# Cross attention and a ternary FFN on one core: x read transposed for the scores, the layer norm folded into Wq and the exponential, one PSUM bank moved from the hidden transposes to the values

## Chip, core and metric

The kernel runs on one core of a Trainium2 chip. The metric is device time in microseconds (us) of one execution, lower is better. Engines: PE is TensorE (matmuls and transposes), DVE is VectorE, ACT is ScalarE, POOL is GpSimd, SP is SyncE, which here only issues DMAs.

## Reference

64 batches of 128 tokens by 128 features. Cut to what matters:

```
h = layernorm(x)                              # eps 1e-5, no gain
q, k, v = h @ Wq, ctx @ Wk, ctx @ Wv          # 16 heads of 64; 77 keys, ctx has 96 features
p = softmax(q k^T / 8)                        # per head, [128 tokens, 77 keys]
x = x + (p v) @ Wo + bo
h = layernorm(x)
act_quant(a): s = 127 / max(|a|) per row; round(a s) / s
weight_quant(w): ternary, scale mean|w|
x = x + bitlinear(silu(bitlinear(h, Wg)) * bitlinear(h, Wu), Wd)    # hidden 512
```

## The kernel before

The weights are joined ahead of the loop: A = Wk Wq^T and W' = Wv Wo per head. For every group of four batches and every head, G = A ctx^T ([128, 4 x 77]) is made one group ahead, and the scores of a batch are xn^T by G for all 16 heads at once (1232 columns in three PSUM banks, six, six and four heads, L1044). The values ctx W' of eight batches are made in 20 fills of 512 columns (L978), go to DRAM and come back in the layout that the product with the probabilities needs. G, scores and values are each three fp32r matmuls: leading part by leading part, and the two cross terms with the rest (`_hi`, `_lo`).

`step(i)` is written once for each engine and run for i = 0 to 67. It is a pipeline over batches: in step i the scores and the softmax are those of batch i; the transposes of the probabilities and the product with the values (`project`, L1029) those of batch i-1; the second norm, the rounding to whole numbers (`x2_*`), gate and up those of batch i-2; the hidden activation (`h_*`) that of batch i-3; transposes of the rounded hidden row (`transpose_h`), `make_down` and `add_down` those of batch i-4. The order of the work on each engine is the order of the calls at the end of its `step`; engines wait for each other by counting semaphores.

Names that come back below: `s_max` (L767, row maxima, DVE), `s_shift` (L772, score minus maximum into `prob`, SBUF), `exp_scores` (L543, ACT), `s_sum`, `s_reciprocal`, `probabilities` (L416, POOL, times the reciprocal), `split_next_g` (L408, POOL, the rest part of G), `h_round` (L715, DVE), `add_down` (L802, DVE). In an odd step three values are filled, in an even one two. In the second and third step of a group DVE also takes the statistics of x two groups on (`stats_pair`).

x reaches the scores in these steps: POOL centres and scales four batches (L373, L379); PE transposes one batch in each step (L912) into the third score bank; ACT copies the leading part (L484), DVE subtracts for the rest (L648), and the next scores wait for it (L1046). The eight banks: three for scores (later in the step also y, the transpose of x2 and that of xn), one for G, one for values, `free_ps[0]` for probability transposes and gate, `free_ps[1]` for probability transposes and up, `free_ps[2]` for the hidden transposes and down.

Of the kernel before, what the change touches and what calls it, by code (L numbers as in the profile page):

```python
# [15 lines left out]
HIDDEN = 512  # L16
# [26 lines left out]
FIRST_FILLS = ((0, 8), (8, 12), (12, 15))  # L43

FIRST_BANKS = (3, 0, 2, 3, 0, 2, 3, 0, 2, 3, 2, 3, 2, 3, 2)
# [16 lines left out]

def v_bank(n):
    return FIRST_BANKS[n] if n < len(FIRST_BANKS) else 3

# [14 lines left out]
def has_next(i):  # L80
    return i < BATCHES - 1


# [8 lines left out]

def steps(step):
    for i in range(BATCHES + LAG):
        step(i, i % TURN, i // GROUP, i // TURN)


def build(nc, x_d, ctx_d, wq_d, wk_d, wv_d, wo_d, bo_d, wf_d, vp_d, out_d):
    with ExitStack() as stack:
# [25 lines left out]
        xn = sb("xn", [128, 2, GROUP, DIM])  # L125
# [12 lines left out]
        xt_hi = sb("xt_hi", [128, 2, TOKENS], F32R)  # L138
        xt_lo = sb("xt_lo", [128, 2, TOKENS], F32R)
# [57 lines left out]
        x_loaded = [sem("x_loaded0"), sem("x_loaded1")]  # L197
        ctx_loaded = [sem("ctx_loaded0"), sem("ctx_loaded1")]
# [5 lines left out]

        a_ready = sem("a_ready")
# [17 lines left out]
        xnt_ready = sem("xnt_ready")  # L223
# [46 lines left out]
        xc_done = sem("xc_done")  # L270
        xn_done = sem("xn_done")
# [10 lines left out]
        def _(sp):  # L282
            def load_x(g, p):
                sp.dma_start(x_in[:, p, :, :], x_d[:, bass.ds(g * GROUP, GROUP), :]).then_inc(x_loaded[p], 16)

# [29 lines left out]
            for half in range(2):  # L315
# [3 lines left out]
                if half == 0:  # L319
                    load_ctx(0, 0)  # L320
            load_x(0, 0)
# [33 lines left out]
        def _(pool):  # L355
# [17 lines left out]
            def norm_center(g, p):  # L373
                pool.wait_ge(mv1_done, g * GROUP + GROUP)
                pool.tensor_tensor(xn[:, p, :, :], x_in[:, p, :, :],
                                   mv1[:, p, :, 0:1].broadcast_to([128, GROUP, DIM]), ALU.subtract)\
                    .then_inc(xc_done, 1)

            def norm_scale(g, p):  # L379
                pool.wait_ge(rstd1_done, g + 1)  # L380
                pool.wait_ge(xc_done, g + 1)
                pool.tensor_tensor(xn[:, p, :, :], xn[:, p, :, :],
                                   rstd1[:, p, :].unsqueeze(2).broadcast_to([128, GROUP, DIM]), ALU.mult)\
                    .then_inc(xn_done, 1)
# [14 lines left out]
            norm_center(0, 0)  # L399
            norm_scale(0, 0)  # L400
# [4 lines left out]
            def step(i, j, g, turn):  # L405
# [49 lines left out]
                second_scales()  # L455
                split_next_g(1)
                hidden_scale()
                split_next_g(2)
                probabilities(0, 0, 12)
                split_next_g(3)  # L460
                probabilities(1, 12, HEADS)
                if next_group(i):
                    if k == 0:
                        norm_rstd(g + 1, 1 - p)
                    elif k == 1:
                        norm_center(g + 1, 1 - p)
                    elif k == 2:
                        norm_scale(g + 1, 1 - p)
                        if next_group(i + GROUP):
                            ctx_lo_part(g + 2, p)  # L470
                    elif k == 3:
                        if i >= GROUP:
                            pool.wait_ge(y_added, i - 3)
                        add_bias(1 - p)

# [3 lines left out]
        def _(act):  # L479
# [4 lines left out]
            def xt_lead(b, use, q):  # L484
                act.wait_ge(xnt_ready, b + 1)
                act.activation(xt_hi[:, q, :], use, ACT.Copy).then_inc(xt_hi_done, 1)
# [15 lines left out]
            def step(i, j, g, turn):  # L502
# [27 lines left out]
                def copy_early(n):  # L530
                    if n < len(early):
                        copy_v(*early[n])
# [671 lines left out]
```

## Time and profile before

| | |
|---|---|
| time, median of 3 | 691.05 us (690.58 to 691.52) |
| profiled execution | 689.52 us, its span 687.7 us |
| busy in the span | PE 95%, DVE 90%, ACT 81%, POOL 74% |
| mean granted PE clock | 0.987 of 2.4 GHz |
| DMA | 94.68 MB, queue q1 at 52.9% of 16 engines |

A profile gives each instruction with start and duration. Neighbours on one engine overlap a little in the rows: DVE starts its next instruction before the last one's record ends, and a matmul's end is modelled and reaches past the start of the next. So what an instruction costs its engine is read from one start to the next where nothing is waited for. The profiled execution is 1.53 us under the median. Of the gate matmuls (L1114) only one of 64 has a record on PE.

### The profile page before, as it was taken

The numbers are of one execution on the slowest core, as the hardware profiler recorded it, in microseconds if no ns is written. First come the engines' busy times: TensorE is split into PE (matmuls) and PEld (weight loads), VectorE is DVE, ScalarE is ACT, GpSimd is POOL, SyncE is SP. The second block draws the span as 40 slices with busy tenths as digits, with TensorE's granted clock in tenths as the row PEclk, the third lists the DMA queues.
The fourth block names the chain that finished last, engine by engine and source line by source line (L and its number), as shares of the span: only waits on it lengthen the run. The fifth ranks groups of instructions, "written<-read, shape, count | busy, mean of one in ns | idle before, by whom it ended". The sixth has DMA issues, their size and how long they took to land.

```text
span 687.7 us, 14930 instructions
## 1 busy us (share of the span) xinstructions
PE 652.4 (95%) x4539; PEld 565.7 (82%) x4602; DVE 619.8 (90%) x1697; ACT 553.8 (81%) x1322; POOL 509.2 (74%) x794
## 2 busy tenths in 40 slices
PE   8799999999999999999999999999999999999873
PEld 7588888888888888888888888888888888888652
DVE  4858999999989999998989999898999989899995
ACT  5768888888988888898888889888888988888653
POOL 3268787788778778878877887887797788778440
PEclk9989999999999999999999999999999999999996
DMA  6365656555465644656555554655456575455410
GB/s 202 107 164 136 155 133 159 130 141 161 107 172 134 153 132 123 159 129 172 133 145 130 136 159 123 178 135 142 129 129 158 127 184 133 113 136 142 137 53 15
DMA packets 169998, 94.68 MB, mean 138 GB/s; under 512 B 5568, under 2 KB 165184, under 8 KB 169920
## 3 DMA queue, kind: packets, MB, share of 16 engines
q1 hardware_dynamic: 169920, 93.73, 52.9%
q8 instruction: 38, 0.62, 0.4%
q14 instruction: 40, 0.33, 0.2%
HBM read 49.14 MB, written 44.56 MB: 136 GB/s over the span
## 4 chain that ended last, share of the span: by engine, by line
PE 48%; DVE 21%; POOL 18%; issue 7%; ACT 4%; DMA 1%; DVEq 0%; another core or an unknown queue 0%; SPq 0%; POOLq 0%; ACTq 0%
PE score_ps L1040 11%; POOL prob L420 8%; POOL g_lo L413 6%; PE free_ps L1024 6%; DVE prob L777 4%; PE score_ps L1066 4%; PE score_ps L1062 3%; PE g_ps L918 3%; PE score_ps L1063 3%; DVE rowsum L781 3%; PE v_ps L990 3%; PE g_ps L920 3%; PE g_ps L919 3%; PE v_ps L991 2%; PE v_ps L992 2%
## 5 line engine op out<-in xcount | busy, mean ns | idle before, releaser
L413 POOL TENSOR_TENSOR g_lo<-g_full,g_hi 128x308 fp32r<-128x308 f32 x240 | 195.6, 815 | 74.2 <-ACT g_full L519 73.2
L420 POOL TENSOR_TENSOR prob<-prob,rowrcp 128x924 f32<-128x924 f32 (+1 forms) x128 | 160.2, 1252 | 6.5 <-DVE rowrcp L786 6.4
L1040 PE MATMUL score_ps<-vp,prob_t 128*128 128x128 f32 (+1 forms) x1280 | 153.7, 275 | 1.6 <-DVE prob L777 1.6
L1040 PEld LDWEIGHTS score_ps<-vp,prob_t 128*128 128x128 f32 (+1 forms) x1280 | 147.9, 192 | 2.4 <-DVE prob L777 2.4
L495 ACT ACTIVATE g_hi<-g_ps 128x308 fp32r<-128x308 f32 x244 | 106.9, 438 | 11.2 <-PE g_ps L920 5.4
L770 DVE TENSOR_REDUCE rowmax<-score_ps 128x12 f32<-128x924 f32 (+1 forms) x128 | 96.0, 791 | 14.6 <-PE score_ps L1066 14.5
L562 ACT ACTIVATE ht<-free_ps 128x512 bf16<-128x512 bf16 x64 | 38.2, 597 | 85.3 <-PE free_ps L1087 85.3
L519 ACT ACTIVATE g_full<-g_ps 128x308 f32<-128x308 f32 x240 | 106.2, 442 | 0.0
L781 DVE TENSOR_REDUCE rowsum<-prob 128x12 f32<-128x924 f32 (+1 forms) x128 | 95.3, 785 | 11.7 <-ACT prob L547 11.6
L777 DVE TENSOR_TENSOR prob<-score_ps,rowmax 128x924 f32<-128x924 f32 (+1 forms) x128 | 100.7, 788 | 0.0
L918 PE MATMUL g_ps<-ctx_hi,at_hi 96*128 96x308 f32 x244 | 96.0, 393 | 4.9 <-ACT g_full L519 3.8
L527 ACT ACTIVATE vst<-v_ps 122x512 f32<-122x512 f32 (+1 forms) x151 | 94.8, 628 | 5.7 <-PE v_ps L992 5.5
L511 ACT ACTIVATE prob_t<-free_ps 128x512 f32<-128x512 f32 (+1 forms) x192 | 95.9, 534 | 3.4 <-PE free_ps L1024 3.0
L547 ACT ACTIVATE prob<-prob 128x924 f32<-128x924 f32 (+1 forms) x128 | 96.0, 750 | 1.3 <-DVE prob L777 1.0
L1024 PE MATMUL free_ps<-ident,prob 128*128 128x128 f32 (+1 forms) x640 | 94.3, 278 | 2.7 <-ACT prob_t L511 1.4
L1024 PEld LDWEIGHTS free_ps<-ident,prob 128*128 128x128 f32 (+1 forms) x640 | 69.9, 139 | 19.1 <-issue 5.9
L1062 PE MATMUL score_ps<-g_hi,xt_hi 128*128 128x462 f32 (+1 forms) x192 | 72.0, 375 | 6.4 <-DVE xt_lo L650 6.2
L990 PE MATMUL v_ps<-wp_hi,ctx_hi 96*122 96x512 f32 (+1 forms) x151 | 74.4, 493 | 0.1
L919 PE MATMUL g_ps<-ctx_lo,at_hi 96*128 96x308 f32 x244 | 74.4, 305 | 0.0
L920 PE MATMUL g_ps<-ctx_hi,at_lo 96*128 96x308 f32 x244 | 73.9, 303 | 0.0
L1066 PE MATMUL score_ps<-g_lo,xt_hi 128*128 128x462 f32 (+1 forms) x192 | 68.7, 358 | 1.5
L1063 PE MATMUL score_ps<-g_hi,xt_lo 128*128 128x462 f32 (+1 forms) x192 | 67.1, 350 | 0.0
(117 smaller groups left out, 1432.2 us busy)
## 6 DMA issues: line engine op xcount, KB each, us to landing
vp<-vp_dram SPq DMA_DIRECT2D x64, 576.0 KB, 5.2
vp_dram<-vst SPq DMA_DIRECT2D x64, 308.0 KB
vp_dram<-vst SPq DMA_DIRECT2D x32, 256.0 KB
vp_dram<-vst SPq DMA_DIRECT2D x32, 180.0 KB
x_in<-x_dram SPq DMA_DIRECT2D x16, 256.0 KB, 4.9
vp_dram<-vst SPq DMA_DIRECT2D x32, 128.0 KB
out_dram<-out_sb SPq DMA_DIRECT2D x16, 256.0 KB, 4.8
vp<-vp_dram SPq DMA_DIRECT2D x64, 40.0 KB, 5.1
```

Source lines behind the costliest of these rows:

```text
L413: pool.tensor_tensor(lo, g_full[:, n % 2, :].rearrange("p (b k) -> p b k", b=GROUP), hi.bitcast(F32), ALU.subtract).then_inc(g_split, 1)
L420: pool.tensor_tensor(part, part, rowrcp[:, j % 2, h0:h1].unsqueeze(2) .broadcast_to([128, h1 - h0, KEYS]), ALU.mult).then_inc(p_ready, 1)
L495: act.activation(g_hi[:, p, :, h * KEYS:(h + 1) * KEYS], bank_[:, 0:GCOLS] .rearrange("p (b k) -> p b k", b=GROUP), ACT.Copy).then_inc(g_h ...
L519: act.activation(g_full[:, n % 2, :], g_ps[:, 0:GCOLS], ACT.Copy).then_inc(g_copied, 1)
L547: act.activation(part, part, ACT.Exp).then_inc(exp_done, 1)
L770: dve.tensor_reduce(out=mx, in_=ps, axis=AX.X, op=ALU.max).then_inc(max_done, 1)
L777: dve.tensor_tensor(pr, ps, mx_b, ALU.subtract).then_inc(s_shifted, 1)
L781: dve.tensor_reduce(out=rowsum[:, q, h0:h1], in_=prob[:, q, h0:h1, :], axis=AX.X, op=ALU.add).then_inc(sum_done, 1)
L918: pe.matmul(out, at_hi[:, h, :], hi, start=True, stop=False)
L1024: last = pe.transpose(PT_BANK[n][0:P_ROWS[c], (c - c0) * TOKENS:(c - c0 + 1) * TOKENS], prob[:, 1 - q, :, :].rearrange("p h k -> p (h k)") ...
L1040: last = pe.matmul(y_ps, prob_t[0:P_ROWS[c], c, :], vp[0:P_ROWS[c], s, c, :], start=(c == 0), stop=(c == P_CHUNKS - 1))
L1066: last = pe.matmul(out, xt_hi[:, q, :], lo, start=False, stop=True)
```

## The change

- x is also given transposed, `xt`, and loaded by group (`load_xt`); ACT copies the leading part of 512 columns once a group, POOL subtracts for the rest. The transposes of xn, the per-batch copy on ACT and subtraction on DVE, and POOL's centring and scaling go.
- The mean is taken out of Wq: DVE sums and subtracts over the 128 features ahead of A (`center_wq`). The deviation multiplies inside the exponential: its `scale` is `rstd1` of the token.
- The hidden transposes go to the second half of `free_ps[0]`, beside the third chunk of probability transposes; down goes to the third score bank. `free_ps[2]` becomes a second bank for the values, in turn with `v_ps`. G keeps its one bank.
- With that the calls in `step` are in another order on PE, DVE, ACT and POOL, also in the first steps; PE's waits are set anew.

```diff
-FIRST_FILLS = ((0, 8), (8, 12), (12, 15))
+FIRST_FILLS = ((0, 7), (7, 12), (12, 15))
 def v_bank(n):
-    return FIRST_BANKS[n] if n < len(FIRST_BANKS) else 3
+    return FIRST_BANKS[n] if n < len(FIRST_BANKS) else 3 - n % 2
-        ht_ps, down_ps = free_ps[2], free_ps[2][:, 0:DIM]
-        y_ps, x2t_ps, xnt_ps = (score_ps[:, n, 0:TOKENS] for n in range(3))
+        ht_ps = free_ps[0][:, :].bitcast(BF16)[:, HIDDEN:2 * HIDDEN]
+        y_ps, x2t_ps, down_ps = (score_ps[:, n, 0:TOKENS] for n in range(3))
...
+            def load_xt(g):
+                sp.dma_start(xt_in[:, :, :], xt_d[:, bass.ds(g * GROUP, GROUP), :]).then_inc(xt_loaded, 16)
...
+            def xt_rest(g, p):
+                pool.wait_ge(xt_hi_done, g + 1)
+                pool.tensor_tensor(xt_lo[:, p, :, :], xt_in[:, :, :], xt_hi[:, p, :, :].bitcast(F32),
+                                   ALU.subtract).then_inc(xt_split, 1)
...
-                        act.activation(part, part, ACT.Exp).then_inc(exp_done, 1)
+                        act.activation(part, part, ACT.Exp, scale=rstd1[:, p, k:k + 1]).then_inc(exp_done, 1)
...
+            def center_wq(half):
+                hs = slice(half * HC, (half + 1) * HC)
+                dve.wait_ge(wq_loaded[half], 16)
+                dve.tensor_reduce(out=wq_sum[:, hs], in_=wq_raw[:, hs, :], axis=AX.X, op=ALU.add).then_inc(wq_summed, 1)
+                dve.wait_ge(wq_summed, half + 1)
+                dve.scalar_tensor_tensor(wq_raw[:, hs, :], wq_sum[:, hs].unsqueeze(2).broadcast_to([128, HC, DIM]),
+                                         -1.0 / DIM, wq_raw[:, hs, :], ALU.mult, ALU.add).then_inc(wq_centered, 1)
...
                 def make_down():
                     if runs(i - 4):
                         pe.wait_ge(ht_copied, i - 3)
+                        if runs(i - 2):
+                            pe.wait_ge(x2r_done, i - 1)
+                        if runs(i):
+                            pe.wait_ge(s_shifted, i * 2 + 2)
...
                 def make_scores():
-                        pe.wait_ge(xt_split, i + 1)
+                        pe.wait_ge(xt_split, g + 1)
+                        if runs(i - 5):
+                            pe.wait_ge(down_added, i - 4)
```

How the order moves, at the places that the prediction speaks of. On PE, from the transpose of x2 to up in a step with three values; `ident,x2r` is that transpose, `ident,xn` the one of xn, `tern,ht` is down, `tern,x2t` first gate, then up, and the triples with `ctx` are G (`at`) or values (`wp`). Before:

```order
L1076 MATMUL score_ps<-ident,x2r 128x128
L913 MATMUL score_ps<-ident,xn 128x128
L990 MATMUL v_ps<-wp_hi,ctx_hi 122x512
L991 MATMUL v_ps<-wp_lo,ctx_hi 122x512
L992 MATMUL v_ps<-wp_hi,ctx_lo 122x512
L1095 MATMUL free_ps<-tern,ht 128x128 x4
L1114 MATMUL free_ps<-tern,x2t 128x512
L918 MATMUL g_ps<-ctx_hi,at_hi 128x308
L919 MATMUL g_ps<-ctx_lo,at_hi 128x308
L920 MATMUL g_ps<-ctx_hi,at_lo 128x308
L1123 MATMUL free_ps<-tern,x2t 128x512
```

The same place of the change:

```order
L1103 MATMUL score_ps<-ident,x2r 128x128
L1001 MATMUL free_ps<-wp_hi,ctx_hi 122x512
L1002 MATMUL free_ps<-wp_lo,ctx_hi 122x512
L1003 MATMUL free_ps<-wp_hi,ctx_lo 122x512
L1130 MATMUL free_ps<-tern,x2t 128x512
L1001 MATMUL v_ps<-wp_hi,ctx_hi 122x512
L1002 MATMUL v_ps<-wp_lo,ctx_hi 122x512
L1003 MATMUL v_ps<-wp_hi,ctx_lo 122x512
L1115 MATMUL score_ps<-tern,ht 128x128 x4
L1141 MATMUL free_ps<-tern,x2t 128x512
```

The transpose of xn is gone, down has moved behind gate and, in a step with three values, behind the last of them, and G of this place now stands ahead of the transpose of x2.

On DVE, from the reciprocal of the first twelve heads to the next row maxima. Before:

```order
L786 RECIPROCAL rowrcp<-rowsum 128x12
L719 TENSOR_SCALAR hbuf<-hbuf,hscale 128x512
L799 TENSOR_TENSOR x<-score_ps,xb 128x128
L650 TENSOR_TENSOR xt_lo<-score_ps,xt_hi 128x128
L786 RECIPROCAL rowrcp<-rowsum 128x4
L810 SCALAR_TENSOR_TENSOR out_sb<-free_ps,ddeq,x 128x128
L723 BN_STATS bst<-x 128x6
L692 SCALAR_TENSOR_TENSOR hbuf<-hbuf,free_ps 128x512
L728 BN_AGGR mv<-bst 128x2
L698 SCALAR_TENSOR_TENSOR hbuf<-free_ps,hdeq,hbuf 128x512
L770 TENSOR_REDUCE rowmax<-score_ps 128x12
```

The same place of the change:

```order
L803 TENSOR_REDUCE rowsum<-prob 128x4
L808 RECIPROCAL rowrcp<-rowsum 128x4
L735 RECIPROCAL hscale<-hstep 128x1
L832 SCALAR_TENSOR_TENSOR out_sb<-score_ps,ddeq,x 128x128
L741 TENSOR_SCALAR hbuf<-hbuf,hscale 128x512
L714 SCALAR_TENSOR_TENSOR hbuf<-hbuf,free_ps 128x512
L745 BN_STATS bst<-x 128x6
L720 SCALAR_TENSOR_TENSOR hbuf<-free_ps,hdeq,hbuf 128x512
L750 BN_AGGR mv<-bst 128x2
L792 TENSOR_REDUCE rowmax<-score_ps 128x12
```

The subtraction for xt is gone, and `h_round` (first L719, then L741) has moved from right behind the first reciprocal to behind `add_down` (L810, then L832).

On POOL, around the scaling of the probabilities in a step without group work; `g_lo` is `split_next_g`. Before:

```order
L413 TENSOR_TENSOR g_lo<-g_full,g_hi 128x4x77
L420 TENSOR_TENSOR prob<-prob,rowrcp 128x924
L413 TENSOR_TENSOR g_lo<-g_full,g_hi 128x4x77
L420 TENSOR_TENSOR prob<-prob,rowrcp 128x308
L427 TENSOR_TENSOR rstd<-mv,eps 128x1
```

The same place of the change:

```order
L447 TENSOR_TENSOR fdeq<-wdeq,xstep 128x2
L450 TENSOR_TENSOR hdeq<-fdeq 128x1
L428 TENSOR_TENSOR prob<-prob,rowrcp 128x924
L428 TENSOR_TENSOR prob<-prob,rowrcp 128x308
L421 TENSOR_TENSOR g_lo<-g_full,g_hi 128x4x77
L459 TENSOR_TENSOR ddeq<-wdeq,hstep 128x1
```

The two scalings now follow each other, and the fourth G split of a step comes behind them.

## Rows read from the trace of the kernel before

**Rows 1.** The page: busy time, share of the span and instructions by engine.

```profile
PE 652.4 (95%) x4539; PEld 565.7 (82%) x4602; DVE 619.8 (90%) x1697; ACT 553.8 (81%) x1322; POOL 509.2 (74%) x794
```

**Rows 2.** Busy time in two stretches: PE, PEld, DVE, ACT, POOL, clock, DMA.

```profile
300.57:381.13 80.56, 79.26 (x558) 69.24 (x565) 75.49 (x210) 68.33 (x166) 64.93 (x101) 1.00 0.56 142
620.00:660.00 40.00, 35.24 (x250) 29.50 (x252) 38.90 (x104) 27.51 (x60) 23.92 (x39) 1.00 0.50 132
```

**Rows 3.** Timeline of DVE, row maxima: start, duration; idle before and its releaser.

```profile
27.38 1.50 DVE L770 TENSOR_REDUCE rowmax<-score_ps 128x12 f32<-128x924 f32 x2
38.60 1.51 DVE L770 TENSOR_REDUCE rowmax<-score_ps 128x12 f32<-128x924 f32 x2 [3.99 <-PE score_ps L1066]
...
58.45 1.50 DVE L770 TENSOR_REDUCE rowmax<-score_ps 128x12 f32<-128x924 f32 x2 [0.42 <-PE score_ps L1066]
...
631.68 1.50 DVE L770 TENSOR_REDUCE rowmax<-score_ps 128x12 f32<-128x924 f32 x2 [0.37 <-PE score_ps L1066]
640.62 1.50 DVE L770 TENSOR_REDUCE rowmax<-score_ps 128x12 f32<-128x924 f32 x2
```

**Rows 4.** Timeline of PE, 407 to 420 us.

```profile
407.00 0.30 PE L1076 MATMUL score_ps<-ident,x2r 128*128 128x128 f32 x1 [0.17 <-DVE x2r L753]
...
409.76 0.37 PE L1062 MATMUL score_ps<-g_hi,xt_hi 128*128 128x462 f32 x1
...
417.08 0.27 PE L1076 MATMUL score_ps<-ident,x2r 128*128 128x128 f32 x1
417.19 0.27 PE L913 MATMUL score_ps<-ident,xn 128*128 128x128 f32 x1
...
417.99 0.40 PE L1095 MATMUL free_ps<-tern,ht 128*128 128x128 bf16 x4
...
418.90 0.39 PE L1123 MATMUL free_ps<-tern,x2t 128*128 128x512 bf16 x1
419.63 0.47 PE L1062 MATMUL score_ps<-g_hi,xt_hi 128*128 128x462 f32 x1 [0.33 <-DVE xt_lo L650]
```

**Rows 5.** Timeline of DVE, 406 to 421 us, parts, and one row late.

```profile
406.50 0.35 DVE L753 TENSOR_SCALAR x2r<-score_ps,xscale 128x128 f32<-128x128 f32 x1
...
411.21 1.50 DVE L770 TENSOR_REDUCE rowmax<-score_ps 128x12 f32<-128x924 f32 x2 [0.17 <-PE score_ps L1066]
412.64 1.11 DVE L777 TENSOR_TENSOR prob<-score_ps,rowmax 128x924 f32<-128x924 f32 x1
413.66 0.67 DVE L703 TENSOR_REDUCE hmax<-hbuf 128x1 f32<-128x512 f32 x1
...
414.57 0.47 DVE L777 TENSOR_TENSOR prob<-score_ps,rowmax 128x308 f32<-128x308 f32 x1
...
415.47 0.47 DVE L642 BATCH_NORM_STATS2 bst<-x_in 128x6 f32<-128x128 f32 x2
...
416.68 1.49 DVE L781 TENSOR_REDUCE rowsum<-prob 128x12 f32<-128x924 f32 x2
418.08 0.22 DVE L786 RECIPROCAL rowrcp<-rowsum 128x12 f32<-128x12 f32 x1
418.22 0.95 DVE L719 TENSOR_SCALAR hbuf<-hbuf,hscale 128x512 f32<-128x512 f32 x1
...
419.58 0.31 DVE L810 SCALAR_TENSOR_TENSOR out_sb<-free_ps,ddeq,x 128x128 f32<-128x128 f32 x1
...
420.71 0.75 DVE L698 SCALAR_TENSOR_TENSOR hbuf<-free_ps,hdeq,hbuf 128x512 f32<-128x512 f32 x1
...
655.70 0.22 DVE L786 RECIPROCAL rowrcp<-rowsum 128x12 f32<-128x12 f32 x1
```

**Rows 6.** The instructions of L719 (`h_round`): duration ns least, median, most.

```profile
L719 DVE TENSOR_SCALAR hbuf<-hbuf,hscale x64: 411/417/959, 65.0 to 681.7; 128x512 f32<-128x512 f32 x64
```

**Rows 7.** Timeline of POOL, beside the long and short `h_round`, and late.

```profile
418.10 0.79 POOL L413 TENSOR_TENSOR g_lo<-g_full,g_hi 128x308 fp32r<-128x308 f32 x1 [1.18 <-ACT g_full L519]
...
656.00 2.50 POOL L420 TENSOR_TENSOR prob<-prob,rowrcp 128x924 f32<-128x924 f32 x2 [1.51 <-DVE rowrcp L786]
```

More of the change, by code:

```diff
@@ L60, in v_last, with load_at @@
     return max(c for c in range(V_CHUNKS) if V_CUTS[c] < (j + 1) * KEYS)
+def load_at(i, j):
+    last = (v_last(j) + 1) * HC - 1
+    return last if i < TURN and any(f == last for f, _ in fills_at(i)) else None
 def v_bank(n):
-    return FIRST_BANKS[n] if n < len(FIRST_BANKS) else 3
+    return FIRST_BANKS[n] if n < len(FIRST_BANKS) else 3 - n % 2
 def v_bank_free(n):
@@ L688, in step @@
                 e, r = (j + 1) % 2, j % 2
+                hidden, second, scores = runs(i - 3), runs(i - 2), runs(i)
                 def h_silu():
@@ L811, in add_down @@
                                                  x1[:, b % GROUP, :], ALU.mult, ALU.add).then_inc(down_added, 1)
-                hidden, second, scores = runs(i - 3), runs(i - 2), runs(i)
+                if hidden:
+                    h_silu()
+                if i == 0:
+                    center_wq(0)
+                if i == 0:
+                    center_wq(1)
                 if i == 0:
                     split_at(0)
+                if second:
+                    x2_stats()
                 if i == 0:
@@ L892, in step @@
                 if scores:
-                    s_reciprocal(0, 0, 12)
+                    s_reciprocal(1, 12, HEADS)
+                if k in (1, 2) and next_group(i) and next_group(i + GROUP):
+                    stats_pair(g + 2, p, turn + 2, 2 * k - 2)
+                if hidden:
+                    h_scale()
+                add_down()
                 if hidden:
                     h_round()
-                add_y()
-                if has_next(i):
-                    split_xt(i + 1, xnt_ps, 1 - q)
-                if scores:
-                    s_reciprocal(1, 12, HEADS)
-                add_down()
             steps(step)
@@ L910, in _ @@
             pe.wait_ge(ident_ready, 2)
-            def transpose_xn(p, k, out):
-                pe.transpose(out, xn[:, p, k, :], ident[:, :]).then_inc(xnt_ready, 1)
             def make_g(bank_, p, h):
@@ L992, in make_v, with make_extra, transpose_h @@
                     pe.matmul(out, lo, whi, start=False, stop=True).then_inc(v_ready, 1)
-                def make_early(n):
-                    if n < len(early):
-                        make_v(*early[n])
+                def make_extra(n):
+                    if n < len(extra):
+                        make_v(*extra[n])
                 def average_weights():
                     pe.wait_ge(wf_summed, 1)
-                    pe.wait_ge(wp_split, 2)
-                    pe.matmul(up_ps[:, 0:3], mean_ones[:, :], wsum[:, :], start=True, stop=True)\
+                    pe.wait_ge(g0_split, HEADS)
+                    pe.matmul(g_ps[:, 0:3], mean_ones[:, :], wsum[:, :], start=True, stop=True)\
                         .then_inc(wmean_ready, 1)
+                def transpose_h():
+                    b = i - 4
+                    if runs(b):
+                        pe.wait_ge(hw_done, b + 1)
+                        if not runs(i - 1) and runs(i - 3):
+                            pe.wait_ge(gate_used, i - 2)
+                        for m in range(4):
+                            last = pe.transpose(ht_ps[:, m * TOKENS:(m + 1) * TOKENS],
+                                                hw[:, m * 128:(m + 1) * 128], ident_bf[:, :])
+                        last.then_inc(ht_ready, 1)
                 def transpose_p(n):
```

296 lines of the change are left out of this document (141 added, 155 removed).

## The prediction, made before the changed kernel ran

> **What bounds the kernel now.** I read the page first, then the busy time of stretches, then the timelines of PE, DVE and POOL over two steps. The page [rows 1] has PE busy 95% and DVE 90%. That of PE says little by itself, since its ends are modelled; the Trainium skill says the same ("Perfetto Trace Analysis", "Identifying the Most-Contended Engine": matmul busy time is a bad measure because matmuls are pipelined). So I go by starts.
>
> From the row maxima of batch 3 at 58.45 to those of batch 60 at 631.68 lie 57 steps in 573.2 us [rows 3]: **10.06 us a step**, 83% of the span. The step of 409.76 to 419.63 fills two values. One value, three matmuls of 512 columns, takes 0.72 there: 417.08 to 417.99 less the transpose of x2 (0.11, to 417.19) and that of xn, which is alike. So 512 columns cost about 0.24, and I price by columns what has no row of its own. PE goes through the step without a stop to up at 418.90 (512 columns) and could have begun the next scores at 419.14; it began them at 419.63, after waiting for the rest of xt from DVE [rows 4]. So PE alone needs 9.38 for a step with two values and 10.10 with three, mean 9.74. DVE alone takes 75.5 us of 80.6 for eight steps [rows 2], 9.4 a step. The measured step is 0.32 over the larger of the two: neither engine is the bound by itself, they hand the step to and fro (scores, maxima, ..., y, xt, scores), and each waits for the other at times [rows 3, 4].
>
> **What goes.** PE: one transpose a step, 0.11 from its start to the next [rows 4]. DVE: one subtraction a step, 0.2 by start to start. With the subtraction goes PE's wait for it. ACT: a copy of 128 columns a step for one of 512 in four steps; POOL: one operation of 512 columns of two in four steps. ACT and POOL wait already, so these two I cost at nothing; POOL was busy 8.1 a step [rows 2] and has 1.9 to cover them. The added load of x (4.2 MB) is 4% of 94.7 MB, on queues about half busy, and each transfer has most of four steps to land: nothing. The scale inside the exponential I cost at nothing too; no row shows a per-token scale on this shape, so its bounds are nothing below and, above, a second pass of the big exponential; I take nothing, because between the big shift's end and the sum of the same heads there now lie 1.4 us of other DVE work (hmax to the second shift, [rows 5]): it would first have to use up that cover.
>
> **The new cycle.** The next scores no longer wait for xt but for `add_down`, and `add_down` waits for a down that PE now makes last but one. I lay one step out from the start D of the first row maxima, by starts [rows 5]. To the start of the x2 rounding: both maxima 1.43 (411.21 to 412.64); shift of twelve heads 1.02; hmax and x2 norm 0.91 (413.66 to 414.57); shift of four heads, maximum of x2 and small ones 0.90 (to 415.47), less 0.07 for a reciprocal that goes later and 0.07 of waiting for a result that other work now covers; one more reciprocal 0.08; the sum of twelve heads 1.02 of the pair's 1.40 (416.68 to 418.08; the shift of as many elements takes as much): 5.3. From there to the transpose on PE 0.50 (406.50 to 407.00, [rows 4, 5]). Transpose and one value to the next matmul 0.91 less the 0.11 of xn, 0.80 [rows 4]; gate 0.24; down to the end of its record 0.40. So `add_down` starts at D + 5.3 + 0.5 + 0.8 + 0.24 + 0.4 = 7.24, with a third value at 7.96. Behind it on DVE: itself, x2 statistics, silu, mean and the product with up 1.80 (419.58 to the end of 420.71's record at 421.46, less the 0.08 by which records overlap, [rows 5]), and `h_round` 0.33 (its short record is 0.41, [rows 6]). The next maxima start at D + 9.37, with three values D + 10.09: **9.73 a step by this cycle**.
>
> PE by itself: scores to x2 transpose 7.32 (409.76 to 417.08, the same instructions in both orders), then 0.80, gate, down and up 0.24 each, G (924 columns) 0.43: 9.27 and 9.99, mean 9.63. The second value bank takes away waits of values for copies, of which the step has almost none. In the two steps of a group with x statistics (0.8 us: 415.47 to 416.68 less rounding and reciprocal, [rows 5]) these lie in the time in which DVE waits for down.
>
> The two are equal within 0.1. Before, the step was 0.32 over PE's own 9.74, for two engines that hand work to and fro. The new cycle has the main handovers in its 9.73 already; for what it leaves out (copies of ACT, the lock below) I add somewhat under half of the 0.32, 0.13: **9.86 a step**, 0.20 less than now. 57 steps: -11.4 us.
>
> **The start.** Row maxima of batch 0 stand at 27.38 and of batch 1 at 38.60, with 3.99 us of idle DVE ahead of the second, because scores wait behind G copies and values [rows 3]. The change puts one value out of step 0 into step 1 and gives them other banks. Bounds: all of the idle goes, -4.0; or the centring lies wholly on the path, two sums and two subtractions of 512 elements at 0.67 (the record of hmax, as many elements, [rows 5]), +2.7. The centring fits mostly under PE's first matmuls; I take -2.0. **The end.** From batch 60 on there are no G and no values, steps are 8.9 us (631.68 to 640.62) and DVE is busy 38.9 of 40 [rows 2]; three steps lose 0.2 each: -0.6. The last chain has the same links.
>
> Sum against the profiled execution: 689.5 - 11.4 - 2.0 - 0.6 = 675.5. The median lies 1.5 above it: **677 us**.
>
> **Rivals.**
>
> *The lock of `h_round`.* Its record is 0.41 us for most and 0.96 at most [rows 6]. The long one of 418.22 began 0.12 after a G split of POOL had begun (418.10), and ended 0.28 after that split did [rows 5, 7]. So this instruction waits for a POOL instruction that is already running. The Trainium skill has the rule ("SBUF — State Buffer", "Who interferes with whom": a VectorE `tensor_scalar` in a two-port mode and a GpSimd instruction exclude each other, the one that starts first keeps the port); by that rule the trace agrees. The change moves `h_round` to D + 7.5, with three values D + 8.2. POOL's big scaling starts 0.30 after the reciprocal (655.70 to 656.00), which is now at D + 5.6; it and the small one take 2.50 together [rows 7]: D + 5.9 to 8.4, then the G split; the small one is some 0.7 of it. Both times fall within 0.2 of a seam, that between the scalings and that before the split. Which side they fall on can't be read from these rows. If in steps with three values `h_round` comes just after a start, each step with three values loses about 0.6: the step is 9.73 + 0.3 = 10.03, and 57 steps give -1.7, with start and end -4.3: **687**. Chance 0.17.
> *Slower.* The same lock in both kinds of step, or a gate held back by ACT's copy of the hidden transposes, which now stands ahead of it: 0.45 more in every step. It decides against the change from 0.25 a step, since start and end bring 2.6. 10.31 a step: +14 - 2.6, **703**. For it: every link from the maxima to `add_down` is in series now, and DVE has 1.4 us less to do while it waits. Against: by the sum above `h_round` comes near the seams, where its wait is short, and ACT is idle 1.5 of 10 us ([rows 2], 68.3 of 80.6), so that the copy should be done when gate is due. Chance 0.08.
> *No give-back.* PE and DVE stop waiting for each other and the step is 9.68: 57 x 0.38 = 21.7 less, with start and end 24: **667**. For it: the long wait for xt once a group goes, and ACT and POOL have more room. Against: it is under the cycle that I laid out, so one of its links would have to be shorter than the rows. Chance 0.18.
> *No change.* The down wait takes the place of the xt wait at the same 10.06 and the start gives back its part: 690 to 692. Chance 0.06.
>
> **How the numbers follow.** The forecast (9.78 to 9.95 a step, 671 to 682) has 0.51. The lower end of the range takes in most of "no give-back", the upper the lock: 666 to 688. A measurement of this kernel can tell 0.2% from no change, 689.7 to 692.4. Faster: 0.51 + 0.17 + 0.18 = 0.86; within: 0.06; slower 0.08.
>
> **What would show it.** The distance of the big row maxima over 57 steps, 9.86 (or 10.0, 9.7, 10.3); in it two kinds of step, 0.7 apart. A wait of DVE's `add_down` for down in steps without x statistics, up to 0.7 us; no wait of PE for xt. The record of `h_round`: 0.41 or about 1.0, and in which steps. Maxima of batch 1 at about 36.5. PE's scores should seldom wait. I am wrong if scores or the x2 transpose wait for something that I costed at nothing (G copies, ht, gate), or if the start takes longer.

## The result: slower by 2%

The changed kernel takes **704.08 us** (median of four runs, 703.26 to 704.90); the kernel before took 690.82 beside it. The ratio is 1.0201, 95% interval 1.0185 to 1.0218. The forecast was 677 us, range 666 to 688: wrong in sign. The profiled execution took 703.33 us, span 701.6. The "Slower" case of the prediction (the lock of `h_round` in both kinds of step, 703 us), given 0.08, is what happened in the steps (10.31 forecast, 10.27 measured). That its total fits as well is in part luck: its start and end, -2.6, were +1.5.

The page after: busy time by engine, as in [rows 1].

```profile
PE 667.2 (95%) x4538; PEld 558.5 (80%) x4538; DVE 622.5 (89%) x1637; ACT 570.8 (81%) x1274; POOL 496.5 (71%) x778
```

The shares hardly move from [rows 1]: an average does not show where 13 us went. The list of waits is more useful (engine, line waited at, who released it: us in all, times, longest):

```profile
DVE out_sb L832 <- PE score_ps L1115: 50.6, 51, 2.7
...
ACT hw L580 <- DVE hbuf L741: 23.5, 63, 1.5
```

No wait for xt is left, as forecast. In its place VectorE waits 50.6 us for down (L1115), and ScalarE 23.5 for `h_round` (L741). Row maxima of VectorE, start and duration, as in [rows 3]; batches 1, 3 and 60:

```profile
33.88 1.51 DVE L792 TENSOR_REDUCE rowmax<-score_ps 128x12 f32<-128x924 f32 x2 [1.75 <-PE score_ps L1093]
55.47 1.12 DVE L792 TENSOR_REDUCE rowmax<-score_ps 128x12 f32<-128x924 f32 x1 [0.24 <-PE score_ps L1093]
641.10 1.08 DVE L792 TENSOR_REDUCE rowmax<-score_ps 128x12 f32<-128x924 f32 x1
```

The 57 steps from 55.47 to 641.10 take 585.6 us, **10.27 a step**, against 10.06 in [rows 3]. Against before: start -3.0 (55.47 for 58.45), steps +12.4, end +4.5 (701.6 - 641.10 = 60.5 for 56.0); sum +13.9, the difference of the spans. Two steps of VectorE, the first with three values and the second with two (the counterpart of [rows 5]):

```profile
301.37 1.47 DVE L792 TENSOR_REDUCE rowmax<-score_ps 128x12 f32<-128x924 f32 x2
306.56 0.34 DVE L775 TENSOR_SCALAR x2r<-score_ps,xscale 128x128 f32<-128x128 f32 x1
309.38 0.35 DVE L832 SCALAR_TENSOR_TENSOR out_sb<-score_ps,ddeq,x 128x128 f32<-128x128 f32 x1 [1.46 <-PE score_ps L1115]
309.64 0.92 DVE L741 TENSOR_SCALAR hbuf<-hbuf,hscale 128x512 f32<-128x512 f32 x1
310.49 0.67 DVE L714 SCALAR_TENSOR_TENSOR hbuf<-hbuf,free_ps 128x512 f32<-128x512 f32 x1
312.03 1.47 DVE L792 TENSOR_REDUCE rowmax<-score_ps 128x12 f32<-128x924 f32 x2
317.21 0.34 DVE L775 TENSOR_SCALAR x2r<-score_ps,xscale 128x128 f32<-128x128 f32 x1
319.33 0.35 DVE L832 SCALAR_TENSOR_TENSOR out_sb<-score_ps,ddeq,x 128x128 f32<-128x128 f32 x1 [0.76 <-PE score_ps L1115]
319.60 0.88 DVE L741 TENSOR_SCALAR hbuf<-hbuf,hscale 128x512 f32<-128x512 f32 x1
320.39 0.68 DVE L714 SCALAR_TENSOR_TENSOR hbuf<-hbuf,free_ps 128x512 f32<-128x512 f32 x1
321.93 1.47 DVE L792 TENSOR_REDUCE rowmax<-score_ps 128x12 f32<-128x924 f32 x2
```

and POOL beside them (the counterpart of [rows 7]; "x2" is the big and the small scaling). A seam is the place where one GpSimd instruction ends and the next begins:

```profile
307.15 2.39 POOL L428 TENSOR_TENSOR prob<-prob,rowrcp 128x924 f32<-128x924 f32 x2
309.50 0.78 POOL L421 TENSOR_TENSOR g_lo<-g_full,g_hi 128x308 fp32r<-128x308 f32 x1
317.80 2.39 POOL L428 TENSOR_TENSOR prob<-prob,rowrcp 128x924 f32<-128x924 f32 x2
320.15 0.97 POOL L421 TENSOR_TENSOR g_lo<-g_full,g_hi 128x308 fp32r<-128x308 f32 x1
```

In the three-value step `h_round` begins at 309.64, 0.14 after the G split began; what follows it begins 0.21 after that split's end (309.50 + 0.78 = 310.28, then 310.49). In the two-value step the big scaling, about 1.7 of the 2.39, ended near 319.50. `h_round` came at 319.60, 0.10 late, when the small one was running: it ended at 320.19, and the next VectorE instruction started at 320.39. Both times it came just past a seam. In all 32 steps of batches 20 to 51 its record is 0.85 to 0.92. Its cost from start to next start is 0.85 and 0.79, for 0.33 forecast; over all 64 (duration ns least, median, most):

```profile
L741 DVE TENSOR_SCALAR hbuf<-hbuf,hscale x64: 478/879/1211, 62.1 to 695.4; 128x512 f32<-128x512 f32 x64
```

[rows 6] had 411, 417, 959. This is the exclusion that the Trainium skill describes ("SBUF — State Buffer", "Who interferes with whom"); the traces here agree. In these two steps it cost what was left of GpSimd's instruction, plus 0.20.

Steps alternate between 10.66 (312.03 - 301.37) and 9.90, as forecast some 0.7 apart.

### The profile page after: what moved, and what is told of

It reads as the page before. It is cut to its first block, busy times and chain, and to the rows that moved or that the text cites. A ratio compares the mean times of both kernels' runs of the same rounds, so it can differ in the third digit from the quotient of the medians.

```text
span 701.6 us, 15066 instructions
## 1 busy us (share of the span) xinstructions
PE 667.2 (95%) x4538; PEld 558.5 (80%) x4538; DVE 622.5 (89%) x1637; ACT 570.8 (81%) x1274; POOL 496.5 (71%) x778
## 4 chain that ended last, share of the span: by engine, by line
PE 66%; DVE 26%; issue 6%; POOL 1%; ACT 1%; DVEq 0%; POOLq 0%
PE score_ps L1065 23%; DVE prob L799 8%; DVE rowmax L792 7%; PE score_ps L1089 5%; PE score_ps L1093 4%; PE score_ps L1090 4%; DVE score_ps L756 3%; PE g_ps L935 3%; PE g_ps L937 3%; PE g_ps L936 3%; PE free_ps L1130 2%; PE score_ps L1115 2%; PE free_ps L1047 2%; PE v_ps L1001 2%; PE v_ps L1003 2%
## 5 line engine op out<-in xcount | busy, mean ns | idle before, releaser
L1065 PE MATMUL score_ps<-vp,prob_t 128*128 128x128 f32 (+1 forms) x1280 | 172.0, 285 | 9.1 <-DVE prob L799 3.9
L1065 PEld LDWEIGHTS score_ps<-vp,prob_t 128*128 128x128 f32 (+1 forms) x1280 | 152.9, 192 | 31.7 <-DVE prob L799 23.8
L428 POOL TENSOR_TENSOR prob<-prob,rowrcp 128x924 f32<-128x924 f32 (+1 forms) x128 | 153.7, 1220 | 5.7 <-DVE rowrcp L808 5.7
L554 ACT ACTIVATE prob<-prob,rstd 128x924 f32<-128x924 f32 (+1 forms) x128 | 104.6, 817 | 51.1 <-DVE prob L799 50.9
L501 ACT ACTIVATE g_hi<-g_ps 128x308 fp32r<-128x308 f32 x244 | 102.7, 421 | 2.0 <-PE g_ps L937 1.9
L525 ACT ACTIVATE g_full<-g_ps 128x308 f32<-128x308 f32 x240 | 102.9, 429 | 0.3 <-POOL g_lo L421 0.3
L803 DVE TENSOR_REDUCE rowsum<-prob 128x12 f32<-128x924 f32 (+1 forms) x128 | 99.8, 780 | 2.0 <-ACT prob L554 2.0
L832 DVE SCALAR_TENSOR_TENSOR out_sb<-score_ps,ddeq,x 128x128 f32<-128x128 f32 x64 | 22.5, 351 | 50.6 <-PE score_ps L1115 50.6
L435 POOL TENSOR_TENSOR rstd<-mv,eps 128x1 f32<-128x1 f32 x64 | 12.1, 190 | 77.3 <-DVE mv L750 77.3
L935 PEld LDWEIGHTS g_ps<-ctx_hi,at_hi 96*128 96x128 f32 x244 | 46.1, 189 | 18.3 <-ACT g_full L525 15.5
```

What stands on the lines that cost most here:

```text
L428: pool.tensor_tensor(part, part, rowrcp[:, j % 2, h0:h1].unsqueeze(2) .broadcast_to([128, h1 - h0, KEYS]), ALU.mult).then_inc(p_ready, 1)
L501: act.activation(g_hi[:, p, :, h * KEYS:(h + 1) * KEYS], bank_[:, 0:GCOLS] .rearrange("p (b k) -> p b k", b=GROUP), ACT.Copy).then_inc(g_h ...
L525: act.activation(g_full[:, n % 2, :], g_ps[:, 0:GCOLS], ACT.Copy).then_inc(g_copied, 1)
L554: act.activation(part, part, ACT.Exp, scale=rstd1[:, p, k:k + 1]).then_inc(exp_done, 1)
L803: dve.tensor_reduce(out=rowsum[:, q, h0:h1], in_=prob[:, q, h0:h1, :], axis=AX.X, op=ALU.add).then_inc(sum_done, 1)
L935: pe.matmul(out, at_hi[:, h, :], hi, start=True, stop=False)
```

## The experiments

Theory **lock**: `h_round`, moved behind `add_down`, meets GpSimd's scalings and G splits. Rivals: the **serial chain** through down costs by itself; **ScalarE's** additions (the scale in the exponential, the copy of the last chunks behind one of G) make the projection and all behind it late; **TensorE is full**. In the table the ratio is to runs of the kernel before made beside each (their medians are 689.32 for a, 690.23 for b, 690.39 for c); start, step and end are of one profiled execution each. "Step" is from the row maxima of batch 3 to those of batch 60, over 57; "start" is the time of batch 3, "end" the rest of the span.

| kernel | median us | ratio to before (95%) | start | step | end |
|---|---|---|---|---|---|
| before | 690.82 | | 58.45 | 10.06 | 56.0 |
| changed | 704.08 | 1.0201 (1.0185-1.0218) | 55.47 | 10.27 | 60.5 |
| a1 round early | 678.15 | 0.9835 (0.9808-0.9862) | 57.28 | 9.84 | 57.7 |
| a2 round before add_down | 685.52 | 0.9944 (0.9924-0.9964) | 55.40 | 9.96 | 60.4 |
| a3 down ahead of gate | 677.91 | 0.9830 (0.9798-0.9863) | 57.03 | 9.83 | 58.2 |
| a4 before, round late | 728.51 | 1.0563 (1.0536-1.0590) | 57.52 | 10.65 | 61.7 |
| b1 = a1 + a3 | 675.30 | 0.9795 (0.9769-0.9821) | 55.40 | 9.79 | 59.3 |
| b2 no scale in exp | 702.17 | 1.0178 (1.0158-1.0198) | 57.06 | 10.25 | 59.1 |
| b3 narrow scalings | 683.85 | 0.9908 (0.9876-0.9941) | 55.41 | 9.95 | 58.6 |
| b4 last copy first | 678.94 | 0.9839 (0.9824-0.9854) | 55.32 | 9.85 | 60.5 |
| c1 = a1 + a3 + b4 | 673.17 | 0.9747 (0.9727-0.9767) | 58.54 | 9.72 | 59.0 |
| c2 = a3 + b4 | 668.06 | 0.9680 (0.9653-0.9707) | 55.35 | 9.66 | 59.8 |
| c3 = a1 + b4 | 674.64 | 0.9769 (0.9732-0.9806) | 55.18 | 9.79 | 57.7 |
| c4 = b1, less value work | 662.38 | 0.9587 (0.9559-0.9616) | 56.80 | 9.57 | 58.7 |

**a1, the rounding early.**

```diff
                     x2_round()
+                if hidden:
+                    h_scale()
+                    h_round()
                 if scores:
                     s_reciprocal(0, 0, 12)
...
-                if hidden:
-                    h_scale()
                 add_down()
-                if hidden:
-                    h_round()
```

> The changed kernel, with the hidden layer's rounding (its reciprocal and the 128x512 rounding) put directly behind the rounding of x2, ahead of the first row-sum reciprocal, instead of behind add_down. Lock theory: behind add_down the rounding stands 0.79 to 0.85 us to the next start because GpSimd is in its scalings or in a G split; in the new place GpSimd has just ended a G split, so the rounding lasts about 0.41 and lies inside VectorE's wait for down (1.46 and 0.76 in the two kinds of step). Between add_down and the next row maxima 0.82 falls away, but the scores still start 0.6 behind add_down and need about 1.5 more, so the row maxima come about 2.1 behind add_down instead of 2.65: step about 9.75 instead of 10.27, time about 674 us (668 to 682). Rival 'TensorE is full': its stream has only 0.3 to 0.7 us of gaps in a step, the step stays above 10.05 and the time above 691.

Measured 678.15 and 9.84 a step: inside the range of the lock, and with all of TensorE's work far below the 691 of "TensorE is full". VectorE and POOL of a step with two values:

```profile
308.93 0.49 DVE L741 TENSOR_SCALAR hbuf<-hbuf,hscale 128x512 f32<-128x512 f32 x1
...
310.61 0.35 DVE L832 SCALAR_TENSOR_TENSOR out_sb<-score_ps,ddeq,x 128x128 f32<-128x128 f32 x1 [0.32 <-PE score_ps L1116]
311.11 0.69 DVE L714 SCALAR_TENSOR_TENSOR hbuf<-hbuf,free_ps 128x512 f32<-128x512 f32 x1
...
312.65 1.50 DVE L792 TENSOR_REDUCE rowmax<-score_ps 128x12 f32<-128x924 f32 x2
```

```profile
307.91 0.79 POOL L421 TENSOR_TENSOR g_lo<-g_full,g_hi 128x308 fp32r<-128x308 f32 x1 [1.20 <-ACT g_full L525]
...
309.64 2.39 POOL L428 TENSOR_TENSOR prob<-prob,rowrcp 128x924 f32<-128x924 f32 x2 [0.52 <-DVE rowrcp L808]
```

The rounding takes 0.49 in all 64 instances (485 to 489 ns) and lies inside the wait for down; `add_down` to row maxima is 2.04 for 2.60 to 2.65. It also gives back most of the end: 57.7.

**a2, one place early only.**

```diff
                     h_scale()
+                    h_round()
                 add_down()
-                if hidden:
-                    h_round()
```

> The changed kernel, with the rounding of the hidden layer one place earlier only: after its reciprocal, directly ahead of add_down. It then starts while GpSimd is in the 128x924 scaling. Lock theory: in the three-value step the scaling ends at about the time that down is ready, so nothing is lost and about 0.55 gained; in the two-value step the rounding waits for the scaling's end 0.3 behind down's end, and gains only about 0.15. Step about 9.9, time about 684 us (678 to 690), slower than the run with the rounding behind x2's, and the record of the rounding stays near 0.9. Without a lock both placements give the same time within 2 us, since both hide 0.4 us in the same wait.

Measured 685.52, in the range given, and 7.4 us above a1 with the same instructions in the same wait; without a lock the two should have been within 2 us. Its record was larger than the 0.9 expected. One VectorE row and the POOL row beside it:

```profile
310.96 1.20 DVE L741 TENSOR_SCALAR hbuf<-hbuf,hscale 128x512 f32<-128x512 f32 x1
```

```profile
310.15 2.57 POOL L428 TENSOR_TENSOR prob<-prob,rowrcp 128x924 f32<-128x924 f32 x2
```

It waits for the big scaling; POOL pays too, 2.57 for 2.39, as the small scaling waits for the rounding.

**a3, down ahead of gate.**

```diff
                 make_v(*fills[1]) if fills else None
+                make_down()
                 make_gate()
...
-                make_down()
                 make_up()
```

> The changed kernel, with down's matmuls put ahead of gate (behind the second value fill) on TensorE, and the rounding left behind add_down. Theory that the serial wait for down costs: add_down starts 0.9 earlier in the three-value step and 0.2 in the two-value step, the rounding then meets the scaling of GpSimd sooner and gives some of it back: step about 10.0, time 686 to 694 us. Lock theory alone: the rounding cannot end before the scalings do (they end at about the place where it starts now), so the gain is under 0.2 a step, time 694 to 703 us.

Measured 677.91, below the whole range that either theory gave. `add_down` starts 1.9 to 2.0 behind x2's rounding, for 2.1 and 2.8 in the changed kernel. A step with three values, VectorE:

```profile
312.56 1.48 DVE L792 TENSOR_REDUCE rowmax<-score_ps 128x12 f32<-128x924 f32 x2
...
319.80 0.34 DVE L832 SCALAR_TENSOR_TENSOR out_sb<-score_ps,ddeq,x 128x128 f32<-128x128 f32 x1
320.05 0.97 DVE L741 TENSOR_SCALAR hbuf<-hbuf,hscale 128x512 f32<-128x512 f32 x1
320.94 0.68 DVE L714 SCALAR_TENSOR_TENSOR hbuf<-hbuf,free_ps 128x512 f32<-128x512 f32 x1
...
322.48 1.50 DVE L792 TENSOR_REDUCE rowmax<-score_ps 128x12 f32<-128x924 f32 x2
```

The lock is as long as in the changed kernel (0.89 to the next start, for 0.85), yet the step is 9.92 for 10.66: `add_down` comes at 7.24 in it for 8.01. So the serial wait for down behind the third value is a cost of its own, 0.74 here, that the lock does not explain. In the other three-value step of a group the record is 0.48 and silu then waits 0.19 for gate's tanh; that step is 9.89. Steps with two values are 9.61 where the record is short and 9.94 where it is 0.97. My expectation had the lock take back what down gives; here it mostly did not.

**a4, only the rounding moved, in the kernel before.**

```diff
-                if hidden:
-                    h_round()
                 add_y()
...
                 add_down()
+                if hidden:
+                    h_round()
```

> The kernel before the change, with nothing changed but the rounding of the hidden layer moved behind add_down. Lock theory: there GpSimd is in the 128x924 scaling (408.47 to 410.34 in the steps of the rows), so the rounding waits for its end and stands for 1.0 to 1.3 us between add_down and the hidden layer's next product, where nothing stood; the row maxima come 0.6 to 0.9 later in a step: time 725 to 740 us. If only its own length counted it would add 0.33 at a place and take 0.33 away at another: 688 to 695 us.

Measured 728.51, +39 us against the 689.32 beside it, in the range of the lock. None of the change's other parts is in it. VectorE and POOL:

```profile
320.43 1.94 DVE L719 TENSOR_SCALAR hbuf<-hbuf,hscale 128x512 f32<-128x512 f32 x1
322.29 0.28 DVE L723 BATCH_NORM_STATS2 bst<-x 128x6 f32<-128x128 f32 x1
```

```profile
320.35 1.73 POOL L420 TENSOR_TENSOR prob<-prob,rowrcp 128x924 f32<-128x924 f32 x1
```

It came 0.08 after the big scaling and waited for all of it. So one instruction, whose own length is 0.33, takes up to 1.9 in its new place; the step is 0.59 longer.

**b1, both moves.** The diffs of a1 and a3 together.

> The changed kernel with both moves: the hidden layer's rounding behind x2's, and down's matmuls ahead of gate. Each alone gave 678. What then bounds it is TensorE's own stream: with down ahead of gate a two-value step of it ran without a gap in 9.25 us, and one value more is 0.69 us: mean 9.6 a step, against 9.85 with either move alone. Expected 661 to 670 us, about 665. Rival: both moves take the same idle time, the wait for down; then they do not add, and the time stays within 3 us of 678.

Measured 675.30: they hardly add, nearer to the rival (within 3 us of 678) than to my 665. With down early, silu waits 0.58 for gate's tanh in two-value steps; the rounding behind `add_down` had filled that wait.

**b2, the exponential without its scale.**

```diff
-                        act.activation(part, part, ACT.Exp, scale=rstd1[:, p, k:k + 1]).then_inc(exp_done, 1)
+                        act.activation(part, part, ACT.Exp).then_inc(exp_done, 1)
```

> The changed kernel, with the exponentials without the per-row scale (so the softmax leaves out the factor 1/deviation of x; nothing else differs). It prices the scale operand: the 128x924 exponential should take 1.00 instead of 1.07 us and the 128x308 one 0.50 instead of 0.57, 0.14 a step. Theory that ScalarE's chain makes the projection, and so x2's transpose, late: the step falls by 0.10 to 0.15, time 695 to 699 us. Lock theory alone: the rounding behind add_down cannot end before the scalings of GpSimd do, but these start earlier too where their sum comes from the exponential, so between nothing and 0.1 a step: 698 to 704 us.

Durations of the exponentials, changed kernel and then this one (busy us, mean ns):

```profile
L554 ACT ACTIVATE prob<-prob,rstd 128x924 f32<-128x924 f32 x64 | 68.2, 1066 | 50.9 <-DVE prob L799 50.9
L554 ACT ACTIVATE prob<-prob,rstd 128x308 f32<-128x308 f32 x64 | 36.4, 568 | 0.1
```

```profile
L554 ACT ACTIVATE prob<-prob 128x924 f32<-128x924 f32 x64 | 62.4, 975 | 53.3 <-DVE prob L799 53.3
L554 ACT ACTIVATE prob<-prob 128x308 f32<-128x308 f32 x64 | 30.6, 477 | 0.4
```

The scale costs 0.09 in each exponential, 0.18 a step on ScalarE, and 0.03 a step on the kernel (702.17). This is the outcome of the lock (698 to 704), not that of ScalarE's chain (695 to 699). x2's transpose came 0.56 behind x2's rounding for 0.65, and the mean record of the hidden layer's rounding rose from 860 to 916 ns: what was gained in time went into the lock.

**b3, the scalings narrowed.**

```diff
-                        part = prob[:, j % 2, h0:h1, :]
+                        part = prob[:, j % 2, h0:h1, 0:2]
...
-                                           .broadcast_to([128, h1 - h0, KEYS]), ALU.mult).then_inc(p_ready, 1)
+                                           .broadcast_to([128, h1 - h0, 2]), ALU.mult).then_inc(p_ready, 1)
```

> The changed kernel, with GpSimd's two scalings of the probabilities only over the first 2 of each head's 77 columns (so most of the softmax's normalisation is left out); VectorE, TensorE and ScalarE have the same instructions in the same places. GpSimd is then idle where the hidden layer's rounding stands. Lock theory: the rounding's record falls from 0.9 to about 0.49 us and its place to the next start from 0.82 to 0.41, the step falls by about 0.4 until the scores bound it (they come about 2.1 behind add_down): step 9.85 to 9.95, time 680 to 686 us. Rival, that the place alone costs (the instruction's own length behind the late add_down, and no lock): time 700 to 706 us, the record stays at 0.9.

Measured 683.85, 9.95 a step, both in the range of the lock. VectorE, a step with two values, and the rounding of the next:

```profile
303.90 1.47 DVE L792 TENSOR_REDUCE rowmax<-score_ps 128x12 f32<-128x924 f32 x2
...
311.21 0.35 DVE L832 SCALAR_TENSOR_TENSOR out_sb<-score_ps,ddeq,x 128x128 f32<-128x128 f32 x1 [0.76 <-PE score_ps L1115]
311.48 0.64 DVE L741 TENSOR_SCALAR hbuf<-hbuf,hscale 128x512 f32<-128x512 f32 x1
...
313.58 1.46 DVE L792 TENSOR_REDUCE rowmax<-score_ps 128x12 f32<-128x924 f32 x2
...
321.87 0.48 DVE L741 TENSOR_SCALAR hbuf<-hbuf,hscale 128x512 f32<-128x512 f32 x1
```

With VectorE's, TensorE's and ScalarE's programs untouched, a shorter neighbour on GpSimd gives back 20 us. Nothing ahead of `add_down` moved (7.31 behind the maxima, for 7.30 in the changed kernel); `add_down` to the next maxima is 2.37 for 2.60, and 2.20 for 2.65 in a step with three values. The 0.64 is the G split, which is still there.

**b4, the last chunks' copy first.**

```diff
-                copy_next_g(2)
                 copy_pt(2)
+                copy_next_g(2)
```

> The changed kernel, with ScalarE's copy of the last two transposed probability chunks put ahead of the whole copy of the third next G, instead of behind it. Theory that this copy makes the projection late (2.47 us from start to next start where 20 matmuls back to back take about 2.2): the projection gets shorter by 0.2 to 0.3, x2's transpose and down start 0.15 to 0.25 earlier, time 690 to 698 us. Rival: the third next G's copy then ends 0.26 later and the projection was not what x2's transpose waited for, or the rounding's lock takes the gain back: 700 to 706 us.

Measured 678.94: -25 us, far more than the 0.15 to 0.25 a step expected, and below the range of either theory. The projection's record fell from 2.71 to 2.39 in the two-value step, and down comes 0.13 earlier in the step; the G split ahead of the scalings is 0.27 later, so the scalings too. VectorE and POOL, two-value step and then three:

```profile
308.96 0.63 DVE L741 TENSOR_SCALAR hbuf<-hbuf,hscale 128x512 f32<-128x512 f32 x1
309.51 0.68 DVE L714 SCALAR_TENSOR_TENSOR hbuf<-hbuf,free_ps 128x512 f32<-128x512 f32 x1
...
319.22 0.55 DVE L741 TENSOR_SCALAR hbuf<-hbuf,hscale 128x512 f32<-128x512 f32 x1
319.69 0.68 DVE L714 SCALAR_TENSOR_TENSOR hbuf<-hbuf,free_ps 128x512 f32<-128x512 f32 x1
```

```profile
307.57 2.57 POOL L428 TENSOR_TENSOR prob<-prob,rowrcp 128x924 f32<-128x924 f32 x2
...
317.10 2.39 POOL L428 TENSOR_TENSOR prob<-prob,rowrcp 128x924 f32<-128x924 f32 x2
319.45 0.97 POOL L421 TENSOR_TENSOR g_lo<-g_full,g_hi 128x308 fp32r<-128x308 f32 x1
```

The rounding now comes ahead of both seams: it waits for what little is left, and the next POOL instruction waits for it (pair 2.57, split 0.97). From start to next start it takes 0.55 and 0.47, for 0.79 and 0.85. The 0.13 on TensorE turned into 0.42 a step.

**c1, c2, c3, combinations.** c1 has the diffs of a1, a3 and b4, c2 those of a3 and b4, c3 those of a1 and b4. The expectations in this order:

> The changed kernel with three moves: the rounding behind x2's, down ahead of gate, and the last transposed chunks copied ahead of the third next G. Two moves gave 675.3 (9.79 a step) with only some 0.2 us of gaps in TensorE's stream of a step. TensorE-full theory: the third move closes the gap ahead of or inside the projection in the three-value steps, 0.05 to 0.15 a step, time 667 to 673 us. Rival: the gaps only move elsewhere, 674 to 678 us.

> The changed kernel, rounding still behind add_down, with down ahead of gate and the copy of the last chunks first. Each alone gave 678 and 679. Both bring add_down earlier by 0.15 to 0.9, so the rounding moves into the scalings of GpSimd in both kinds of step. If the place of the seams decides, it waits longer than in either alone (record 0.7 to 1.0), but this wait lies partly beside the scores that TensorE still makes: 9.75 to 9.9 a step, 673 to 682 us. If TensorE's stream is the bound, 670 to 675 us.

> The changed kernel with the rounding behind x2's and the copy of the last chunks first, down left behind gate. The rounding no longer meets GpSimd, so what the copy gives is only its own 0.15 a step (down 0.1 to 0.15 earlier): from 678.2 to 668 to 673 us by the chain through down; within 2 us of 678 if the copy's gain in the run with it alone was all the lock.

c2 is the fastest full kernel: 668.06, ratio to before 0.968. It ends below its range for the seams and just under that for the full TensorE, and leaves the rounding where the change put it, still with a median record of 0.76. Its 9.66 is near what the prediction gave for TensorE alone, 9.63. c1 came to the edge of its range (673.17), c3 between those of its two theories (674.64) and 3.5 below a1, of which 2.1 is the start. Its step is 9.79 for a1's 9.84: with the rounding out of the lock the copy gives 0.05 a step, with the rounding in it (b4) 0.42. So most of b4's gain is the lock's.

**c4, is TensorE then the bound?** The kernel of b1, with one of a value's three products left out.

```diff
-                    pe.matmul(out, hi, wlo, start=False, stop=False)
-                    pe.matmul(out, lo, whi, start=False, stop=True).then_inc(v_ready, 1)
+                    pe.matmul(out, hi, wlo, start=False, stop=True).then_inc(v_ready, 1)
```

> The kernel with two moves (rounding behind x2's, down ahead of gate; 675.3 us, 9.79 a step), with the third product of each value fill left out (the low part of the context times the high part of the weights), 0.23 us of TensorE at 2.5 a step; nothing else differs. TensorE-full theory: the step falls by most of 0.57, to 9.2 to 9.4, time 641 to 652 us. Rival, that VectorE or ScalarE bounds it: the step falls by less than 0.2, time over 664 us.

Measured 662.38 and 9.57 a step: -0.22 from b1, between both theories. TensorE is the bound for a part only. VectorE is busy 75.98 of 80 us from 300 to 380, or 9.1 a step; that it and the handovers stop the rest is not shown by a run.

## Why the prediction was wrong, by its steps

The prediction named the mechanism, the lock, and then took it into the sum too small: the term `h_round` 0.33 behind `add_down` was 0.82. D is, as in the prediction, the start of a step's first row maxima.

- **D to x2's rounding**: 5.3 forecast, 5.19. Right, though the terms named add up to 5.22, not 5.3.
- **Rounding to x2's transpose**: 0.50 forecast, 0.65 (306.56 to 307.21). The projection ends late, because the copy of the last chunks stands behind a G copy on ScalarE (b4: 0.49), and in part because of the scale (b2: 0.56). The step "the scale costs nothing" was nearly right (0.03 a step); the order of copies beside it was not looked at.
- **Transpose to down** (value, gate): 1.04 and 1.76 forecast, 1.03 and 1.73. So gate is not held back by ACT's copy of the hidden transposes, the other cause that the "Slower" case named. One value was priced at 0.72 where the rows give 0.69; it took 0.70. **Down to `add_down`** 0.40 forecast, 0.44. Right. `add_down` came at D + 7.30 and 8.01, for 7.24 and 7.96: what down's new place costs (a3) was in the forecast. Only VectorE's wait for it was longer, 0.76 and 1.46 for "up to 0.7".
- **Behind `add_down`: `h_round` 0.33**. This is the step that failed. It took 0.85 and 0.79, +0.5 in *every* step. The prediction saw the lock, put `h_round` within 0.2 of a seam in both kinds of step, and then took the short record of [rows 6] for the sum and 0.25 for both lock cases together. The rows after show it 0.14 and 0.10 past the seams; b3 and a4 show the lock alone.

  What carried it past: it was laid out at D + 7.5 and 8.2 and came at 7.57 and 8.27, but the seams, laid out at about 7.7 and 8.4, came at 7.46 and 8.13. The scalings took 2.35 to the start of the split; the 2.50 of [rows 7] was of a pair whose big one began while `h_round` ran (655.83 to 656.24), and had grown by 0.11.

  On the near side of the seams it costs 0.47 to 0.55 (b4), clear of GpSimd 0.41 (b3, 321.87 to 322.26); 0.33 was its price in the old place. So of the 0.5 the lock is about 0.41, and 0.08 its own length.
- **The cycle**: 9.73 + 0.13 forecast, 10.27 measured. 0.5 (`h_round`) and 0.15 (transpose) less 0.11 (first link) make 10.27 from 9.73; nothing was left for the allowance of 0.13.
- **TensorE alone, 9.63**: c2 came down to 9.66 and no run with all of the work went under it. That it is TensorE's floor is not shown, as c4 found TensorE the bound for a part only.
- **The start**: -2.0 forecast, -3.0; maxima of batch 1 at 33.88 for about 36.5. But the profiled execution of before had a slower TensorE there (below); against executions of the change and its variants in which it was slower too (a1, a3, b2, c1, c4: 56.80 to 58.54) it is -1.7 to +0.1. So that the start came out near the forecast is in part luck.
- **The end**: -0.6 forecast, +4.5. The forecast did not apply its own cycle to steps without values. There gate waits for the copy of x2's transpose, not for a value: `add_down` at D + 7.00 and 0.27 long, `h_round` 0.41 with next to no wait, 1.54 behind it: 9.22 a step for 8.92 before. Up to the last row maxima (669.41 for 658.46) that makes 1.5 of the 4.5. In the last four steps down, `add_down`, `h_round`, silu run one after another; the end is 57.7 in a1 and c3, so 2.8 of the 4.5 are the place of the rounding. The other 1.7 were not taken apart.

Late in the changed kernel, with no G split near:

```profile
657.97 0.35 DVE L832 SCALAR_TENSOR_TENSOR out_sb<-score_ps,ddeq,x 128x128 f32<-128x128 f32 x1 [0.55 <-PE score_ps L1115]
658.24 0.49 DVE L741 TENSOR_SCALAR hbuf<-hbuf,hscale 128x512 f32<-128x512 f32 x1
658.65 0.67 DVE L714 SCALAR_TENSOR_TENSOR hbuf<-hbuf,free_ps 128x512 f32<-128x512 f32 x1
```

The idea of the change is not what costs: with two operations reordered (c2) it is 3.2% faster than the kernel before. Both reorderings put back what that kernel had: down ahead of gate, and the last chunks' copy ahead of the third next G's.

## What to carry to other kernels

When an instruction that excludes another engine moves, lay both engines' timelines over each other and price it from both sides of the nearest seam; a cost that jumps within 0.1 us must not enter a sum at its lower value. Put such an instruction into a wait where the other engine has just ended (a1), or shift the neighbour (b4). And test several small reorderings before a large change is judged: three of them were worth 25 us each alone, two of them (c2) 36 together, all three 31.

## What the runs showed that was not expected

A VectorE rounding that is locked out starts its successor 0.20 us after GpSimd's instruction ends, and GpSimd's next one grows by 0.18 (0.79 to 0.97).

TensorE's clock differs in the start between executions. Between 30 and 40 us, before and changed (last but two: granted clock, 0.66 and 1.00; c1 has 0.66 too):

```profile
30.00:40.00 10.00, 7.81 (x29) 6.36 (x30) 5.71 (x17) 6.32 (x14) 6.47 (x7) 0.66 0.58 156
```

```profile
30.00:40.00 10.00, 9.01 (x57) 7.81 (x58) 6.32 (x11) 9.70 (x22) 8.13 (x9) 1.00 0.51 147
```

Where the mean is 0.66 or 0.83, it had for part of these 10 us the lower of its two levels (1.2 GHz for 2.4). What set it off stays open: from 20 to 25 and from 25 to 30 us PE was busy 3.77 and 4.66 us in c1, where the clock fell, and 3.75 and 4.04 in c2, where it did not. Where it fell the start is 56.8 to 58.5, elsewhere 55.2 to 55.5. c3's runs came at 672.6 and 672.8 with a mean clock of 0.990, and at 676.5 and 676.9 with 0.986 and 0.983. So some 2 to 4 us between medians of four runs can be this, as an estimate from these times, and c1's distance to c2 (5.1) in part: c1's profiled start is 3.2 later.
